# Turning the gathered rows of an expert stage with TensorE instead of with DMA transposes

**Trace summary.** One profiled execution on the slowest core, in us unless ns is written; L12 is line 12 of the kernel. 1 busy time (PEld: TensorE's weight loads), 2 busy tenths in 40 slices (PEclk: granted clock), 3 DMA queues, 4 the chain that ended last, 5 costly groups with the idle time before them and its releaser, 6 DMA issues. The chain is left out here.

```text
span 2175.8 us, 40720 instructions
## 1 busy us (share of the span) xinstructions
PE 1718.5 (79%) x11479; PEld 1080.7 (50%) x11479; DVE 1376.6 (63%) x2853; ACT 1048.2 (48%) x1882; POOL 797.3 (37%) x1108
## 2 busy tenths in 40 slices
PE   2678888988998998898898896008799999999900
PEld 1333344444444444444444444007688888888800
DVE  5577887888888888888888873172233333333366
ACT  1155466656656655665666562053244444444423
POOL 3000111424333442433343144604345555444467
PEclk9588799999999989999999995558899999999955
DMA  4446535455454535544453421073644444444387
GB/s 157 122 114 181 165 105 150 96 137 147 104 136 118 151 87 145 140 112 128 113 151 95 127 71 49 11 232 89 181 102 104 104 102 103 102 103 103 82 264 245
DMA packets 235021, 273.51 MB, mean 126 GB/s; under 512 B 123152, under 2 KB 168080, under 8 KB 234768
## 3 DMA queue, kind: packets, MB, share of 16 engines
q1 hardware_dynamic: 186272, 163.04, 30.7%
q0 software_dynamic: 31600, 87.85, 13.6%
q10 hardware_dynamic: 17024, 20.97, 3.0%
HBM read 147.37 MB, written 105.51 MB: 116 GB/s over the span
## 5 line engine op out<-in xcount | busy, mean ns | idle before, releaser
L778 ACT ACTIVATE a_probs<-stp 128x512 f32<-128x512 f32 x1024 | 573.2, 598 | 500.7 <-PE stp L686 497.3
L958 DVE TENSOR_REDUCE a_mx<-sm 128x1 f32<-128x512 f32 x1024 | 679.9, 682 | 202.8 <-PE sm L678 199.9
L678 PE MATMUL sm<-k_st,q_st 48*128 48x512 f32 x1024 | 469.2, 512 | 113.5 <-DVE a_mx L958 76.8
L686 PE MATMUL stp<-q_st,k_st 50*128 50x512 f32 x1024 | 456.9, 511 | 29.2 <-DMA q_st<-mt_d 26.7
L678 PEld LDWEIGHTS sm<-k_st,q_st 48*128 48x128 f32 x1024 | 187.8, 203 | 474.2 <-DVE a_mx L958 292.5
L1356 DVE SCALAR_TENSOR_TENSOR e_h<-ps_u,u_scale,e_sg 128x512 f32<-128x512 f32 x144 | 108.1, 751 | 320.5 <-PE ps_u L1280 288.9
L656 PE MATMUL cacc<-a_probs,v_aug 128*32 128x512 f32 x2048 | 303.6, 667 | 1.3 <-ACT a_probs L778 1.2
L1250 POOL DMA_INDIRECT pair_d<-e_yw,e_pair x144 | 141.9, 985 | 274.8 <-ACT e_yw L1336 249.4
L1278 PE MATMUL ps_g<-e_x_t,we_hi 128*128 128x256 f16 x576 | 158.3, 275 | 75.9 <-DMA e_x_t<-e_xg 75.9
L686 PEld LDWEIGHTS stp<-q_st,k_st 50*128 50x128 f32 x1024 | 182.7, 201 | 48.4 <-issue 20.9
L1325 ACT ACTIVATE e_sg<-ps_g,g_scale 128x512 f32<-128x512 f32 x144 | 98.9, 687 | 205.0 <-PE ps_g L1280 199.2
(11 more groups left out here) (212 smaller groups left out, 3036.0 us busy)
## 6 DMA issues: line engine op xcount, KB each, us to landing
qk_d<-a_qk_hi SPq DMA_DIRECT2D x256, 128.0 KB, 2.4
q_st<-qk_d SPq DMA_DIRECT2D x128, 192.0 KB, 3.4
k_st<-qk_d SPq DMA_DIRECT2D x128, 192.0 KB, 4.2
qk_d<-a_qk_lo SPq DMA_DIRECT2D x128, 128.0 KB, 4.0
f_acc<-pair_d SPq DMA_DIRECT2D x32, 512.0 KB, 6.2
y_d<-a_y POOLq DMA_DIRECT2D x16, 512.0 KB, 4.7
a_xp<-in_L_attn_hidden_states POOLq DMA_DIRECT2D x16, 512.0 KB, 8.0
a_yp<-y_d POOLq DMA_DIRECT2D x16, 512.0 KB, 8.9
```

The lines of the kernel that those rows point to most:

```text
L678: te.matmul(sm[r % 2][:], q_st[at:at + KR, ga, slot, t * P:(t + 1) * P], k_st[at:at + KR, ga, slot, :], start=True, stop=True).then_inc(sm ...
L686: te.matmul(stp[r % 2][:], k_st[at:at + KM, g, r // 2, j * P:(j + 1) * P], q_st[at:at + KM, g, r // 2, :], start=True, stop=True).then_inc ...
L778: sc.activation(probs[:, j % 2, r, :], stp[r % 2][:], ACT.Exp, scale=HD ** -0.5).then_inc(exp_done, 1)
L958: ve.reduce_max(mx[:, ga % 2, row:row + 1], sm[r % 2][:], AX_X).then_inc(max_done[r % 2], 1)
```

**Timings so far.**

| | before |
|---|---|
| median of 3 runs | 2177.7 us (2172.41 to 2187.18) |
| profiled execution, its own time | 2177.7 us |
| its span in the trace | 2175.8 us |
| TensorE matmuls busy | 1718.5 us (79%) |
| VectorE busy | 1376.6 us (63%) |
| ScalarE busy | 1048.2 us (48%) |
| GpSimd busy | 797.3 us (37%) |
| expert stage, first to last projection | 1479.2 to about 2060 us |

**Reference program.**

```python
logits_BSE = jnp.einsum('BSD,DE->BSE', x, router_kernel_DE)
weights_BSK, indices_BSK = jax.lax.top_k(jax.nn.softmax(logits_BSE), 2)
...
gating_BSEF = jnp.einsum('BSD,EDF->BSEF', x, kernel_gating_EDF)
act_BSEF = jax.nn.silu(gating_BSEF)
up_BSEF = jnp.einsum('BSD,EDF->BSEF', x, kernel_up_EDF)
fuse_BSEF = act_BSEF * up_BSEF
down_BSED = jnp.einsum('BSEF,EFD->BSED', fuse_BSEF, kernel_down_EFD)
out_BSD = jnp.einsum('BSED,BSE->BSD', down_BSED, full_weights_BSE)
```

**Change tried.** The DMA transposes of the SyncE queue are taken out. TensorE turns the gathered rows of tile i + 1 with eight transposes against an f16 identity, between the two halves of tile i; they go to one of two new PSUM banks, and ScalarE copies the bank to `x_t` (now two buffers instead of four) between its two `silu` operations. GpSimd's gather waits for the TensorE transposes in place of the DMA ones. The table entries are loaded by a queue with nothing else on it but the twelve loads, up to eight tiles ahead; the twelve loads thus follow right behind the table loads of the first eight tiles.

```diff
--- before.py
+++ after.py
@@ -993,8 +993,6 @@
 U = 8
 RB = 4
 SUB = 2
-XT = 4
-PAIRS_AHEAD = 4
 TE = SUB * P
 DUMP = 2048
 
@@ -1164,20 +1162,22 @@
 
         pair = sb("pair", [P, U, SUB, 4], I32)
         xg = sb("xg", [P, 4, SUB, 512], F16)
-        x_t = sb("x_t", [P, XT, 4 * N], F16)
+        x_t = sb("x_t", [P, 2, 4 * N], F16)
         sg = sb("sg", [P, 2, 2 * N])
         h = sb("h", [P, 2, 2, 2 * N])
         h_t = sb("h_t", [P, 2, 2, 4 * N], F16)
         yw = sb("yw", [P, 4, SUB, 256])
+        ident16 = sb("ident16", [P, P], F16)
+        ps_x = [ctx.enter_context(nc.psum_tensor(f"ps_x{i}", [P, 4 * N], F16)) for i in range(2)]
         ps_g = [ctx.enter_context(nc.psum_tensor(f"ps_g{i}", [P, 2 * N], F32)) for i in range(2)]
         ps_u = [ctx.enter_context(nc.psum_tensor(f"ps_u{i}", [P, 2 * N], F32)) for i in range(2)]
         ps_y = [ctx.enter_context(nc.psum_tensor(f"ps_y{i}", [P, SUB, 256], F32)) for i in range(2)]
 
         pair_in = [sem(f"pair_in{k}") for k in range(U)]
         x_in, stored = [sem(f"x_in{k}") for k in range(4)], [sem(f"stored{k}") for k in range(4)]
-        xt_in = [sem(f"xt_in{k}") for k in range(XT)]
+        xt_full, xt_free = sem("xt_full"), sem("xt_free")
         g_full, u_full, sg_done, h_done = sem("g_full"), sem("u_full"), sem("sg_done"), sem("h_done")
-        passed = sem("passed")
+        passed, ident_done = sem("passed"), sem("ident_done")
         h_hi, h_lo = sem("h_hi"), sem("h_lo")
         y_full, yw_done = sem("y_full"), sem("yw_done")
 
@@ -1203,31 +1203,17 @@
         with nc.Block() as block:
             @block.sync
             def _(sp):
-                def pairs(i, k, o):
+                def body(i, k, o):
 
                     off = sp.value_load(R["tile_off"][0:1, bass.ds(i, 1)], min_val=0, max_val=E * RT - TE)
                     wait(sp, stored[k % 4], 16 * SUB * (2 * o + k // 4 - 1))
                     sp.dma_start(pair[:, k], table_d[bass.ds(off, TE), :].rearrange("(s p) c -> p s c", p=P)).then_inc(pair_in[k], 16)
 
-                def x_turn(i, k, o):
-
-                    sp.wait_ge(x_in[k % 4], 16 * SUB * (o * (U // 4) + k // 4 + 1))
-                    wait(sp, u_full, 2 * (i - XT + 1))
-                    for s in range(SUB):
-                        turned = x_t[:, k % XT, :].rearrange("p (c n) -> p c n", c=4)[:, :, s * P:(s + 1) * P]
-                        sp.dma_start_transpose(turned, xg[:, k % 4, s, :]).then_inc(xt_in[k % XT], 16)
-
                 def rows_ahead():
 
                     for n in range(ahead(T)):
                         sp.dma_start(R["x2_ahead"][:, n], x2_d[n * 512:(n + 1) * 512, :].rearrange("(t p) h -> p t h", p=P)).then_inc(R["x2_ahead_in"], 16)
 
-                def body(i, k, o):
-                    if there(i, PAIRS_AHEAD):
-                        pairs(i + PAIRS_AHEAD, (k + PAIRS_AHEAD) % U, o + (k + PAIRS_AHEAD) // U)
-                    x_turn(i, k, o)
-                for k in range(PAIRS_AHEAD):
-                    pairs(k, k, 0)
                 steps(sp, body, rows_ahead)
 
             @block.gpsimd
@@ -1235,8 +1221,7 @@
                 def gather(i, k, o):
 
                     pool.wait_ge(pair_in[k], 16 * (o + 1))
-                    if there(i, -4):
-                        pool.wait_ge(xt_in[k % XT], 16 * SUB * (2 * o + k // 4))
+                    wait(pool, xt_full, i - 3)
                     for s in range(SUB):
                         carry(pool, passed)
                         pool.indirect_dma_start(xg[:, k % 4, s, :], None, xn2_d,
@@ -1264,6 +1249,14 @@
             def _(pe):
                 te = nc.tensor
 
+                def x_turn(i, k, o):
+                    pe.wait_ge(x_in[k % 4], 16 * SUB * (o * (U // 4) + k // 4 + 1))
+                    wait(pe, xt_free, i - 1)
+                    for s in range(SUB):
+                        for c in range(4):
+                            last = te.transpose(ps_x[k % 2][:, c * N + s * P:c * N + (s + 1) * P], xg[:, k % 4, s, c * P:(c + 1) * P], ident16[:])
+                    last.then_inc(xt_full, 1)
+
                 def weight(part, e, at, width):
 
                     return R[part][:, bass.ds(e + at, width)]
@@ -1273,7 +1266,7 @@
                     for q in range(2):
                         out = ps[half][:, q * N:(q + 1) * N]
                         for c in range(2):
-                            x_hi, x_lo = (x_t[:, k % XT, (2 * a + c) * N:(2 * a + c + 1) * N] for a in range(2))
+                            x_hi, x_lo = (x_t[:, k % 2, (2 * a + c) * N:(2 * a + c + 1) * N] for a in range(2))
                             at = which * 1024 + c * F + (2 * half + q) * P
                             te.matmul(out, weight("hi", e, at, P), x_hi, start=(c == 0), stop=False)
                             te.matmul(out, weight("hi", e, at, P), x_lo, start=False, stop=False)
@@ -1300,15 +1293,19 @@
                     e = first_weight(i)
                     last_e = first_weight(i - 1) if there(i, -1) else None
                     for k in range(U):
-                        pe.wait_ge(xt_in[k % XT], 16 * SUB * (o * (U // XT) + k // XT + 1))
+                        pe.wait_ge(xt_free, i + k + 1)
                         project(i + k, k, e, 0, 0, ps_g, g_full, sg_done)
                         project(i + k, k, e, 1, 0, ps_u, u_full, h_done)
+                        if there(i, k + 1):
+                            x_turn(i + k + 1, (k + 1) % U, o + (k + 1) // U)
                         project(i + k, k, e, 0, 1, ps_g, g_full, sg_done)
                         project(i + k, k, e, 1, 1, ps_u, u_full, h_done)
                         next_e = first_weight(i + k + 1) if k < U - 1 else None
                         if there(i, k - 1):
                             down(i + k - 1, (k - 1) % U, last_e)
                         last_e, e = e, next_e
+                pe.wait_ge(ident_done, 1)
+                x_turn(0, 0, 0)
                 body(0, 0)
                 for o in range(1, NTL // U - 1):
                     body(o, o * U)
@@ -1318,6 +1315,11 @@
             @block.scalar
             def _(act):
                 sc = nc.scalar
+
+                def x_copy(i, k):
+                    act.wait_ge(xt_full, i + 1)
+                    wait(act, u_full, 2 * (i - 1))
+                    sc.activation(x_t[:, k % 2, :], ps_x[k % 2][:], ACT.Copy).then_inc(xt_free, 1)
 
                 def silu(i, k, half):
                     act.wait_ge(g_full, 2 * i + half + 1)
@@ -1338,16 +1340,20 @@
 
                 def body(i, k, o):
                     silu(i, k, 0)
+                    if there(i, 1):
+                        x_copy(i + 1, (k + 1) % 2)
                     silu(i, k, 1)
                     high(i, k)
                     if there(i, -1):
                         weighted(i - 1, (k - 1) % U, o if k >= 1 else o - 1)
+                x_copy(0, 0)
                 steps(act, body)
                 weighted(NTL - 1, U - 1, NTL // U - 1)
 
             @block.vector
             def _(dve):
                 ve = nc.vector
+                ve.tensor_copy(ident16[:], R["ident"][:]).then_inc(ident_done, 1)
 
                 def hidden(i, k, half):
                     dve.wait_ge(u_full, 2 * i + half + 1)
```

**Estimate beforehand.** The prediction took the expert stage to be bound by TensorE alone: 35 us of added transposes, less 15.4 of wait, 1.3 of low clock and 2 at the start, made 16 us more, 2194 us, range 2180 to 2218.

**Effect.** Slower: a run takes 0.66% more time than it did.

| | before | changed |
|---|---|---|
| median of 7 runs | 2180.76 us (2172.41 to 2187.8) | 2195.05 us (2189.19 to 2201.82) |
| ratio, with its 95% interval | | 1.0066 (1.0045 to 1.0088) |
| span of the profiled execution | 2175.8 us | 2192.6 us |
| start to first gather | 1470.4 us | 1478.4 us |
| expert stage: first gather to last down matmul | 595.9 us | 606.7 us |

What follows compares the result with a forecast made beforehand.

Steps and rivals of the forecast that it cites:

- TensorE bounds the stage and the old transposes were hidden: Expert stage, about 1560 to 2060 us: TensorE busy 100 of 100 us, added work paid in full, queue's transposes hidden.
- 0.06 us a transpose, 35 us in all: Eight f16 transposes in each of 72 tiles: 0.48 us a tile, 35 us in all, bounds 31 and 45.
- Half of the f32 pitch: Estimate of an f16 transpose's pitch on TensorE: half of 0.125 us for an f32 one, 0.062 us.
- half of the pitch of 256 columns: Estimate of a 128-column transpose's pitch on TensorE: half that of the 256-column matmul, 0.054 us.
- The copy sets nothing: ScalarE's copy in each tile, 1.06 us for a like one, lies in the next twelve matmuls' 1.3 us.
- The wait of 15.4 us for a turned tile behind the twelve loads: TensorE's second wait, with turns behind twelve loads that took 18.66 us to issue on one queue: 15.4 us goes.
- About 1.3 us of low clock behind it: TensorE's low clock just behind the 15.4 us wait: about 1.3 us goes with that wait.
- 2 us at the start: Start wait of 60.5 us: some 2 us go as two queue transposes become eight transposes and a copy.
- The sum, 16 us more: Whole kernel: 35 - 15.4 - 1.3 - 2 = 16 us more, 2194 us.
- The other side, level at 2178 us: Whole kernel level at 2178 us: pitch 0.054, gathers undisturbed, a few us of hidden wait gone; no separate chance given.
- The slow side, early loads that hold up the first gathers: Stage start: twelve loads delay first gathers some 10 us; with pitch 0.078, 2214 us; no separate chance given.

**Why the prediction came true.**

**The cause.** The forecast was 2194 us, the measured time 2195.05. The kernel is 0.66% slower (2195.05 against 2180.76 us) because the turning of the gathered rows moved from DMA, where it was hidden, to TensorE, which was already full in the expert stage but for the start and one wait. Eight transposes of 0.056 us lengthen each tile from 7.86 to 8.306 us, 31.6 us over the stage. With every transpose done twice the stage took 32.7 us more, with seven of eight left out from the ninth tile on 25.2 us less: 0.056 us a transpose both ways.

**Why it is only 14 us.** The change also took the turns off the queue in which they stood behind twelve loads of 512 KB. That ended one wait of 15.4 us and the 2.5 us that TensorE then lost at low clock. The kernel before, DMA transposes kept and its twelve loads spread one to a tile, had that gain alone: 2166.34 against 2185.45 us, about 1% faster, with 1.1 us of waits left. So the gain doesn't need TensorE's turning, and the stage of the changed kernel is 26.7 us longer than the stage of that one (606.7 against 580.0 us).

Step by step:

- *TensorE bounds the stage and the old transposes were hidden.* So it was: TensorE 100 of 100 us busy at granted clock 1.00 before and after, and the DMA share halved without gain.
- *0.06 us a transpose, 35 us in all.* The size was a little high: 0.056 us and 31.6 us. Half of the f32 pitch, 0.0625 us, was too high, half of the pitch of 256 columns, 0.054 us, a little low. Between 256 columns (0.109 us) and 128 (0.056) lie 0.053 us, 128 columns at 2.4 GHz, so a fixed 2 to 3 ns goes with each. The Trainium skill, "TensorE: Matmul & The Clock Gate", section "Wait — 56ns, not 53.3ns?", states 55.6 ns from start to start for back-to-back matmuls of 128 columns at full clock; the transposes of this trace agree, with 56 ns.
- *The copy sets nothing.* Right: 1.02 us, done 0.29 us ahead of the silu's input. Done twice, it added 1.0 us to the first tile and no wait to the others: TensorE stayed full, and the stage took 608.1 us against 606.7.
- *The wait of 15.4 us for a turned tile behind the twelve loads goes.* It did: behind the start of the stage TensorE waited for no turned tile.
- *About 1.3 us of low clock behind it.* Too small by half: 24 matmuls took 5.09 instead of 2.61 us, 2.5 us. The forecast gave no source for its term; the gap between two silu operations there, 3.89 us where 2.62 is usual, gives 1.3, but it spans only part of the slow stretch.
- *2 us at the start.* 2.4 us, from gather to first projection 6.4 instead of 8.8 us. The low clock at the start was 0.4 us shorter as well, but that is scatter as far as is known: 19 matmuls were slow in the changed kernel and 23 in the kernel before, but 17 with seven of eight transposes left out from the ninth tile on and 22 with the copy done twice.
- *The sum, 16 us more.* It was about 5 us too high for the stage: 3.4 us too much for the transposes and 2.0 too little for what is won back. The terms as measured give 10.9 us, the stage's own time 10.8. The medians differ by 14.3 us, with an interval of 9.8 to 19.2; no run shows where the 3.5 us above the stage's 10.8 lie. The forecast was also added to a median of three runs, 2177.7 us, where the kernel before had 2180.76 in the comparison. So the direction and the rough size came from the right mechanism, and that 2194 fell within about 1 us of 2195.05 is luck.
- *The other side, level at 2178 us, if a transpose costs 0.054 us and a few us of hidden wait go.* Its terms don't add up to that: 31 - 18.7 makes 12 us more, 2190, and some 12 us of hidden wait would have had to go, not a few. The measured terms leave room for none: 10.9 us against the stage's 10.8.
- *The slow side, early loads that hold up the first gathers.* It didn't happen: the twelve loads were issued within 15.63 us, from 5.9 us behind the first gather on, and TensorE waited for no gather behind the first. Gathers run three tiles ahead, 25 us.

**What to carry to other kernels.**

Before work is moved from a DMA queue to an engine, ask which of the two the stage waits for: an engine that is busy 100 of 100 us pays for each added instruction by its pitch, however idle the rest is. When a DMA operation seems to be what the engine waits for, look at what stands ahead of it in its queue; bulk loads issued in one block can delay a small transfer by more than the transfer costs, and spreading them may be all that is needed. Cost a short matmul by the start times of a run of them, not by the duration of one (here 56 ns against 220).

**What the runs showed that was not expected.**

- The part ahead of the expert stage is the same in all six kernels, yet it took from 1467.2 to 1482.9 us in their traces. This goes with the granted clock of TensorE between 20 and 1300 us: 0.90 in the two shortest (1467.2 and 1470.4), 0.88 or 0.89 in the others. Why the clock differs wasn't tried. That scatter of 15.7 us is more than the difference looked for, so spans of single executions can't settle it, while stage times could: each came within 2 us of what had been forecast, where for two of the four ratios the forecast lay just outside the measured interval.
- The transposes didn't lower the clock: 1.00 in every window of the full stage, with 8 of 80 TensorE instructions transposes and with 16 of 88. The Trainium skill, "TensorE: Matmul & The Clock Gate", "Part 4: PE-mode transpose", says that the full clock doesn't engage for transposes, as they don't count as busy in the same way. In this stage they stand among matmuls, and there the traces show nothing of it; no run here sets the two apart.
- With the DMA transposes gone the packets of the whole kernel fell from 235021 to 156690, and the DMA share of the stage from 0.45 to 0.23. In this kernel nothing waits for that room.
